# A row-tiled second attention, and a quantised network without clips and loops

### What is the reference?

```python
# second attention, per head h of 16 (x after a layer norm, kv_rope of 64 columns)
scores = einsum('bhsr,bhlr->bhsl', q_r, k_r)
attn = softmax(scores, axis=-1)
ctx_c = einsum('bhsl,bld->bhsd', attn, kv_rope)
out = einsum('bhsd,hkd->bshk', ctx_c, w_kc_kv).reshape(b, s, H * K) @ Wo.T

# second network
def _quant_input(x):
    s = 127.0 / jnp.clip(jnp.max(jnp.abs(x), axis=-1, keepdims=True), 1e-05, None)
    return jnp.clip(jnp.round(x * s), -128.0, 127.0) / s
x1, x3 = jnp.split(einsum('bsd,fd->bsf', _quant_input(x), w13), 2, axis=-1)
gated = jnp.square(relu(x1)) * x3
inner = _rmsnorm(gated, norm_w, 1e-05)
out = einsum('bsh,dh->bsd', _quant_input(inner), w2)
```

### What was edited?

Scores are computed on half the rows of the array for each head (`tile_position`), each head has a bank of its own, and keys are read without zeros. The context's matmuls alternate between the heads. The steps are written out, with another order on each engine: queries are spread over the steps, two ahead of the first. In the network the clips are left out (the quotient by the largest value stays within the bounds), the rounding offset is subtracted by ScalarE after the transposes, which are now float32, and the loops are written out, so that the statistics are read where they lie.

```diff
             def att_scores(g):
-                    mm = pe.matmul(bank[t][:, :], qT[:, j, t * P:(t + 1) * P],
-                                   kblk[:, bass.ds(b, 1), :, :].rearrange("p b h s -> p (b h s)"),
-                                   start=True, stop=True)
-                    mm.then_inc(sc_mm, 1)
+                for t in range(TB):
+                    for h in range(2):
+                        if g > 0 and t == 0:
+                            pe.wait_ge(ex2_ready, 4 * g + 2 * h - 1)
+                        rows = slice(h * CD, (h + 1) * CD)
+                        mm = pe.matmul(bank[h][:, t * S:(t + 1) * S], qT[rows, j, t * P:(t + 1) * P], kT2[rows, b, :],
+                                       start=t == 0, stop=True, tile_position=(h * CD, 0), skip_group_check=True)
+                        if t == 1:
+                            mm.then_inc(sc_mm, 1)
             def att_context(g):
-                for h in range(2):
-                    for m in range(TB):
-                        mm = pe.matmul(bank[4 + j % 2][h * CD:(h + 1) * CD, 0:S], kvb[:, m, :],
-                                       ET2[:, j % 2, h, m, :], start=m == 0, stop=m == 1,
+                for m in range(TB):
+                    for h in range(2):
+                        mm = pe.matmul(bank[4 + g % 2][h * CD:(h + 1) * CD, 0:S], kvr[:, b * TB + m, 0, :],
+                                       ET2[:, g % 2, h, m, :], start=m == 0, stop=m == 1,
                                        tile_position=(0, h * CD))
 # TensorE
-            for j in range(AH // 2):
-                att_queries(0, j, first=True)
+            att_queries(0, 0)
+            att_queries(0, 1)
+            for g in range(STEPS + 2):
+                if g >= 2:
+                    att_back_transposes(g - 2)
+                if g < STEPS:
+                    att_scores(g)
+                if (0, g + 2) in QUERY:
+                    att_queries(0, g + 2)
+                if g >= 2 and ((g - 2) // 8 + 1, (g - 2) % 8) in QUERY:
+                    att_queries((g - 2) // 8 + 1, (g - 2) % 8)
+                if g % 8 == 1 and g // 8 + 1 < B:
+                    att_ln_transposes(g // 8 + 1)
+                if g % 8 == 2 and g // 8 > 0 and g < STEPS:
+                    att_output(g // 8 - 1)
+                if g >= 2:
+                    att_context(g - 2)
 # ScalarE
-                for h in range(2):
-                    act.activation(kblk[h * CD:(h + 1) * CD, n, h, :], bank[6][h * CD:(h + 1) * CD, 0:S],
-                                   ACT.Copy).then_inc(kvT_ready, 1)
+                act.activation(kT2[:, n, :], bank[6][:, 0:S], ACT.Copy).then_inc(kvT_ready, 1)
+            for g in range(STEPS + 2):
+                if g >= 2:
+                    att_back_evac(g - 2)
+                if g < STEPS:
+                    att_exp(g, 0)
+                if (0, g + 2) in QUERY:
+                    att_query_evac(0, g + 2)
+                if g >= 2 and ((g - 2) // 8 + 1, (g - 2) % 8) in QUERY:
+                    att_query_evac((g - 2) // 8 + 1, (g - 2) % 8)
+                if g % 8 == 1 and g // 8 + 1 < B:
+                    att_ln_evac(g // 8 + 1)
+                if g < STEPS:
+                    att_exp(g, 1)
-            def ff_integers(n, g):
-                act.wait_ge(f_t2, n + 1)
-                act.activation(q2[:, g, :], tmp2[:, :], ACT.Identity, bias=unround[:, :]).then_inc(f_q2, 1)
             def ff_back_evac(n, g):
-                act.activation(q2T[:, g, 0:5 * P], trs[:, 0:5 * P], ACT.Copy).then_inc(act_step, 1)
-                act.activation(q2T[0:HID - 5 * P, g, 5 * P:6 * P], trs[0:HID - 5 * P, 5 * P:6 * P],
-                               ACT.Copy).then_inc(f_q2T, 1)
+                act.activation(q2T[:, g, 0:4 * P], bank[6][:, :], ACT.Identity, bias=unround[:, :]).then_inc(act_step, 1)
+                act.activation(q2T[:, g, 4 * P:6 * P], bank[3 * g + 2][:, 0:2 * P], ACT.Identity,
+                               bias=unround[:, :]).then_inc(f_q2T, 1)
 # TensorE: the transposes of the second quantisation
-                    mm = pe.transpose(trs[0:m, k * P:(k + 1) * P], q2[:, g, k * P:k * P + m], identh[:, :])
+                    dst = bank[6][0:m, k * P:(k + 1) * P] if k < 4 else bank[3 * g + 2][0:m, (k - 4) * P:(k - 3) * P]
+                    mm = pe.transpose(dst, tmp2[:, g, k * P:k * P + m], ident[:, :])
 # VectorE
-                    link(dve.tensor_copy(fnow[:, :], fstat[:, bass.ds(b, 1), :].rearrange("p o c -> p (o c)")), base)
-                link(to_integers(tmp1[:, :], xln[:, t, :], scl1[:, 0:1], base), base)
-                dve.tensor_scalar(q1[:, t, :], tmp1[:, :], ROUND, None, ALU.subtract).then_inc(f_q1, 1)
+                dve.tensor_scalar(tmp1[:, t, :], xln[:, t, :], scl1[:, 0:1], ROUND, ALU.mult, ALU.add).then_inc(f_q1, 1)
-                to_integers(tmp2[:, :], weighed[:, :], scl2[:, 0:1], base).then_inc(f_t2, 1)
+                dve.tensor_scalar(tmp2[:, g, :], weighed[:, :], scl2[:, 0:1], ROUND, ALU.mult, ALU.add).then_inc(f_t2, 1)
-            with dve.Fori(1, B - 1) as b:
+            for n in range(TB, NT - TB):
```

More of the change, by code:

```diff
@@ L73, with query_order @@
 SHARED = shared_order()
+STEPS = B * AH // 2
+def query_order():
+    order = [(0, 0), (0, 1)]
+    for g in range(STEPS):
+        if g + 2 < AH // 2:
+            order.append((0, g + 2))
+        if g >= 2 and (g - 2) // 8 + 1 < B:
+            order.append(((g - 2) // 8 + 1, (g - 2) % 8))
+    return {q: n + 1 for n, q in enumerate(order)}
+QUERY = query_order()
 def build(nc, a, out):
@@ L515, in _ @@
             sp.dma_start(nwb[:, :], a["nw"].partition_broadcast(P)).then_inc(ld_nw, 16)
-            with sp.Fori(0, B) as b:
+            for b in range(B):
                 for t in range(TB):
@@ L1025, in ff_in @@
                 pe.wait_ge(f_g_ready, max(n, 1) if isinstance(n, int) else n)
[L1026 to L1034, removed]
+                for u, lo, w, bk, c in ((0, 0, 512, 0, 0), (1, 0, 512, 1, 0), (0, 512, HID - 512, 2, 0),
+                                        (1, 512, HID - 512, 2, HID - 512)):
+                    if (u, bk) == (0, 2):
+                        pe.wait_ge(f_q2T, max(n, 1) if isinstance(n, int) else n)
+                    i = 0
+                    for part in range(3):
+                        for k in range(KT):
+                            mm = pe.matmul(bank[3 * g + bk][:, c:c + w], q1T[:, g, k * P:(k + 1) * P],
+                                           w13p[:, part, k, u * HID + lo:u * HID + lo + w],
+                                           start=i == 0, stop=i == 5)
+                            i += 1
                 mm.then_inc(f_a_mm, 1)
             def ff_back_transposes(n, g):
-                pe.wait_ge(f_q2, n + 1 + 1)
+                pe.wait_ge(f_t2, n + 1)
                 pe.wait_ge(f_q1T, min(n + 3, NT) if isinstance(n, int) else n + 3)
+                pe.wait_ge(f_q2T, n + 1)
                 for k in range(6):
                     m = min(P, HID - k * P)
-                    mm = pe.transpose(trs[0:m, k * P:(k + 1) * P], q2[:, g, k * P:k * P + m], identh[:, :])
+                    dst = bank[6][0:m, k * P:(k + 1) * P] if k < 4 else bank[3 * g + 2][0:m, (k - 4) * P:(k - 3) * P]
+                    mm = pe.transpose(dst, tmp2[:, g, k * P:k * P + m], ident[:, :])
                 mm.then_inc(f_q2T_mm, 1)
@@ L1053, in ff_out @@
                 mm.then_inc(f_o_mm, 1)
[L1056 to L1078, removed]
+            for g in range(STEPS + 2):
[13 more added lines that the diff above has]
+                    att_context(g - 2)
+                if g == STEPS - 3:
                     ff_in_transposes(0, 0, first=True)
-                if j == 7:
+                if g == STEPS - 1:
                     pe.wait_ge(f_q1T, 1)
@@ L1095, in _ @@
             ff_out(0, 0)
-            with pe.Fori(1, B - 1) as b:
+            for b in range(1, B - 1):
                 for t in range(TB):
@@ L1297, in att_ln_evac @@
                 act.wait_ge(l2_T_mm, b + 1)
-                act.wait_ge(q_mm, b * 8 + 1)
-                act.activation(xT3[:, :, :].rearrange("p k s -> p (k s)"), bank[6][:, :],
+                if b >= 2:
+                    act.wait_ge(q_mm, QUERY[b - 2, AH // 2 - 1] + 1)
+                act.activation(xT3[:, b % 2, :, :].rearrange("p k s -> p (k s)"), bank[7][:, :],
                                ACT.Copy).then_inc(l2_T_evac, 1)
[L1302 to L1307, removed]
@@ L1370, in _ @@
             att_ln_evac(0)
-            for j in range(AH // 2):
-                att_query_evac(0, j, first=True)
-            att_exp(0, 0, first=True)
-            att_exp(0, 1, first=True)
-            act.wait_ge(combined, 1)
-            with act.Fori(0, B - 1) as b:
-                for j in range(2, AH // 2):
-                    att_back_evac(b, j - 2)
-                    att_exp(b, j)
-                    if j == 3:
-                        att_ln_evac(b + 1)
```

(121 more changed lines are left out.)

202 lines of the change are left out of this document (64 added, 138 removed).

### What does the profiler show before the change?

How to read it: one execution, slowest core, us unless ns; L and a number is a source line. 1 busy time by engine, 2 the same in 40 slices (tenths; PEclk the granted TensorE clock), 3 DMA queues, 4 the chain that set the end, 5 groups by cost and what they waited for, 6 DMA issues and landing times.

```text
span 564.7 us, 10017 instructions
## 1 busy us (share of the span) xinstructions
PE 479.2 (85%) x3100; PEld 299.6 (53%) x3100; DVE 333.6 (59%) x987; ACT 281.0 (50%) x710; POOL 212.7 (38%) x369
## 2 busy tenths in 40 slices
PE   3897898878869989878968899899999987978886
PEld 2554555545434346556744566565666644644553
DVE  5887756577455556556603643645445487479872
ACT  1676776666342343224636563465266245244651
POOL 1576655555050445555002433333242244123221
PEclk9999999999898989899969999999999999988995
DMA  9994000000107425896500000000000000000000
GB/s 227 349 219 153 1 1 2 2 1 20 38 19 163 139 70 135 219 243 108 159 26 0 2 2 0 0 0 0 0 0 0 0 2 0 1 2 19 19 11 28
DMA packets 34568, 33.57 MB, mean 59 GB/s; under 512 B 5888, under 2 KB 32864, under 8 KB 34272
## 3 DMA queue, kind: packets, MB, share of 16 engines
q1 hardware_dynamic: 30224, 28.14, 17.8%
q0 software_dynamic: 3072, 4.33, 4.2%
q10 hardware_dynamic: 1232, 0.60, 0.5%
HBM read 26.44 MB, written 6.62 MB: 59 GB/s over the span
## 4 chain that ended last, share of the span: by engine, by line
PE 61%; DVE 14%; issue 11%; ACT 10%; POOL 1%; DMA 1%; ACTq 0%; DVEq 0%; POOLq 0%
PE bank L965 7%; PE bank L940 6%; PE bank L977 5%; PE bank L819 4%; PE bank L955 4%; PE bank L633 3%; PE bank L987 3%; PE bank L1031 3%; PE bank L709 3%; PE bank L594 2%; PE bank L843 2%; DVE work L1530 2%; PE bank L653 2%; PE bank L757 2%; PE bank L1051 2%
## 5 line engine op out<-in xcount | busy, mean ns | idle before, releaser
L2057 POOL TENSOR_SCALAR work<-work,R 128x256 f32<-128x256 f32 x128 | 59.0, 479 | 98.2 <-DVE R L1810 98.2
L1323 ACT ACTIVATE work<-bank,nmx 128x256 f32<-128x256 f32 x128 | 58.9, 472 | 50.7 <-DVE nmx L1798 50.7
L1993 POOL TENSOR_SCALAR work<-work,M 128x256 f32<-128x256 f32 x128 | 60.4, 488 | 38.8 <-DVE M L1530 38.6
L965 PE MATMUL bank<-work 128*128 (+1 forms) x128 | 60.3, 593 | 1.2 <-ACT work L1323 1.2
L1798 DVE TENSOR_REDUCE nmx<-bank 128x2 f32<-128x512 f32 x64 | 43.5, 689 | 28.1 <-PE bank L965 27.7
L1530 DVE CUSTOM_DVE_ANT_0 work<-bank,Nw 128x256 f32<-128x256 f32 x128 | 46.5, 419 | 12.8 <-PE bank L601 12.4
L1140 ACT ACTIVATE bank<-bank 128x512 f32<-128x512 f32 x64 | 34.6, 585 | 23.1 <-PE bank L601 22.9
L633 PE MATMUL bank<-ident,work 128*128 128x128 f32 x256 | 36.8, 282 | 5.7 <-issue 5.4
L977 PE MATMUL bank<-arena,kvb 128*64 128x256 f32 x256 | 34.9, 391 | 6.9 <-DVE arena L1789 6.8
L1147 ACT ACTIVATE work<-bank 128x512 f32<-128x512 f32 x64 | 35.5, 605 | 7.2 <-PE bank L633 7.2
L1789 DVE COPY arena<-bank 128x512 f32<-128x512 f32 x32 | 22.1, 691 | 27.3 <-PE bank L955 27.1
(11 more groups left out here) (221 smaller groups left out, 938.4 us busy)
## 6 DMA issues: line engine op xcount, KB each, us to landing
work<-in_wg SPq DMA_DIRECT2D x16, 176.0 KB
work<-in_wu SPq DMA_DIRECT2D x16, 176.0 KB
work<-in_wd SPq DMA_DIRECT2D x16, 176.0 KB
ysum<-eoS SPq DMA_DIRECT2D x18, 128.0 KB, 9.8
arena<-in_wq SPq DMA_DIRECT2D x1, 2048.0 KB, 10.2
arena<-in_woT SPq DMA_DIRECT2D x1, 2048.0 KB, 17.3
arena<-in_kcqT SPq DMA_DIRECT2D x1, 1536.0 KB, 21.9
Pw<-in_w13T SPq DMA_DIRECT2D x4, 352.0 KB, 6.6
```

What stands on the lines that cost most here:

```text
L965: mm = pe.matmul(bank[t][:, :], qT[:, j, t * P:(t + 1) * P], kblk[:, bass.ds(b, 1), :, :].rearrange("p b h s -> p (b h s)"), start=True, s ...
L1323: act.activation(E2[:, j % 2, t, h, :], bank[t][:, h * S:(h + 1) * S], ACT.Exp, bias=nmx[:, j % 2, t, h:h + 1], accum_out=S2[:, j % 2, t, ...
L1993: pool.tensor_scalar(L[:, i % 4, t, :], L[:, i % 4, t, :], -1.0, M[:, i % 4, t:t + 1], ALU.mult, ALU.add).then_inc(d_ready, 1)
L2057: pool.tensor_scalar(E2[:, j % 2, t, h, :], E2[:, j % 2, t, h, :], R2[:, j % 2, t, h:h + 1], 1.0, ALU.mult, ALU.mult).then_inc(en2_ready, 1)
```

### How long did it take before?

| what | value |
|---|---|
| median of 3 runs | 566.09 us (562.62 to 567.32) |
| the profiled execution: its time, its span | 566.53 us, 564.7 us |
| busy share of the span: TensorE, VectorE, ScalarE, GpSimd | 85%, 59%, 50%, 38% |
| chain that ended last: PE, DVE, issue, ACT | 61%, 14%, 11%, 10% |
| first query of the second attention starts | 290.25 us |
| a step with two queries: start of its back transposes, and of the next | 380.20 us, 385.74 us |
| mean of one exponential (128x256), in the whole kernel | 472 ns |
| TensorE busy, granted clock, 411 to 451 us (attention) | 39.39 of 40 us, 1.00 |
| TensorE, VectorE busy, granted clock, 500 to 525 us (network) | 22.23, 21.57 of 25 us, 0.86 |
| clip of 704 columns, clip of 256, subtraction of 256 (VectorE) | 0.53, 0.29, 0.29 us |
| the same tile's conversion to bf16 (ScalarE, 704 columns) | 0.88 us |

### Did it help?

New time over old: 0.9599, so faster.

The changed kernel took 544.02 us (median of 4 runs, 538.0 to 544.54); the kernel before, on the same chip, 566.71 us. The ratio is 0.9599, 95% interval 0.95 to 0.9697: faster by 4%; the medians differ by 22.7 us. The profiled execution took 544.01 us.

The account below looks back on a forecast made before the run. TensorE paced the attention before; afterwards a 4.1 us loop of scores, maxima and exponentials would hold its steps, and TensorE's 7 us per tile the network. Gains 8 + 9 + 12 = 29 us gave 537 us, range 520 to 554.

Parts of the forecast that it names:

- 8 in the attention's steps: Second attention: 32 steps, each a loop of about 4.1 us against an old average of 4.4, give about 8 us.
- 9 ahead of them: Ahead of the first attention step: six of eight queries (9.97 us in all) move away; with halved key evictions about 9 us.
- 12 in the network: Quantised network: clips, subtraction, statistics copy and a stall go, saving about 1.5 us for each of eight tiles, 12 us.
- the scores would fall from 1.88 to 0.95 us: Attention step: score matmuls cut to 256 columns on half the rows take about 0.95 us if both row groups run together.
- a loop of scores, maxima and exponentials of 4.1 us: Attention step: next scores wait for maxima and exponentials, with a query's eviction between; the loop is about 4.1 us.
- The interleaved context: Attention step: alternating the context's matmuls between heads saves perhaps 0.15 us.
- move into the steps, where TensorE now waits: Six of the eight queries ahead of the first step go into steps where TensorE waits; with key evictions about 9 us.
- the copy of 1.53 us "at the loop's turn": Network, VectorE: the statistics copy at the loop's turn, 1.53 us, goes; half of that counts per tile.
- TensorE's 7 us per tile then binds: Network: with VectorE's work cut, TensorE's 7 us sets the tile instead of 8.54 us, about 1.5 us less per tile.
- The way to the other side: Attention: float32 row groups do not overlap, loop 5.1 us, TensorE loses clock and the network's gain, 575 us; slower 0.07.

### Why the prediction came out as it did

The forecast was 537 us, 29 us less, from 8 in the attention's steps, 9 ahead of them and 12 in the network. Measured were 544.02 us; by the traces the three gains are 5.9, 7.2 and 9.0 us. Direction and order of size held; each term was too large, two steps of the reasoning were wrong, and part of the network's 9.0 us is clock.

- **The main cause.** The largest part that an experiment isolates is the row tiling: with the scores taken on all 128 rows against half-zero keys again, and all else as changed, the attention took 184.30 us instead of 176.17 and the keys 1.7 us more, 9.8 of the span's 22.5 us. Next comes the network's shorter way to its second matmul: with clips, subtraction and conversion put back, the network took 78.66 instead of 73.37 us. Of those 5.3 us, 3.3 lie between the second gate and the last, at a granted clock of 1.00 in both; part of the rest is clock, since the last tile's second matmul took 4.13 us at 0.50 in one and 2.24 at 1.00 in the other.
- **The row tiles' size.** It was said that the scores would fall from 1.88 to 0.95 us and that a loop of scores, maxima and exponentials of 4.1 us would hold the step. Scores fell to 1.06, and steps with one query take 4.16 or 4.29 us. That the 4.1 came so near is luck: TensorE was busy for all of the 41.35 us of eight such steps and an output, and without the tiles for all of 44.39 (4.63 a step), so TensorE's own work sets a step's length and not that loop. The gain is 0.47 us in a step of 4.16, not the 0.67 by which the scores fell, because the transposes ahead of the tiled matmuls and the query behind them grow by 0.09 and 0.10 us. The Trainium skill, page "TensorEngine Tiling (Array Packing)", section "Key Properties", says that a change of the tiling mode drains TensorE; these 0.09 and 0.10 us agree with that. The interleaved context was credited with 0.15 us and gave none: 1.02 us before and after.
- **The step that failed: queries "move into the steps, where TensorE now waits".** TensorE hardly waited in such steps: before the change it was busy for 39.39 of 40 us in a stretch of the attention, and a step with two queries took 5.54 us against 3.71. In four steps that hold two queries, the second stood 1.60 us behind the first one's eviction, and three of these steps took 6.86 or 6.87 us, one 6.55. With the eight queries put back ahead of the steps, 4.7 us were lost there and 8.9 us won behind. With only the second query's bank changed, three of those steps took 5.03 us and one 5.76, 6.3 us less in the four (the attention fell by 8.3, but 1.8 of that lay behind the third output, where the granted clock was 1.00 against 0.95), and the kernel 538.66 us beside 569.23 for the kernel before.
- **The 9 us ahead of the steps** were 7.2: 1.8 from the halved key evictions and 5.4 from the six queries, where six eighths of the 9.97 us would be 7.5. The two that are left take 4.62 us to the first scores: they run at a granted clock of 0.50, against 0.69 for the eight before, and the second waits 0.56 us for the first one's eviction. The saving was real but was paid again behind it: the first nine steps rose from 50.94 to 55.89 us, and the time from the first scores to them from 6.23 to 7.73.
- **The other step that failed: the copy of 1.53 us "at the loop's turn".** It was no loop's turn. The copy waited for GpSimd's multiplication. Once it was gone, the norm waited there, 1.60 us instead of 0.40; with the copy put back and the loops still written out, copy and norm took 1.48 and 0.41 us. The Trainium skill, page "SBUF — State Buffer", section "SBUF: two separate sides", says that VectorE, in a two-port mode or with two inputs in SBUF, shares a port pair with GpSimd as an exclusive lock, and that the loser blocks fully. The traces agree: the blocked operation ends 0.03 to 0.15 us behind GpSimd's. Whether these operations ran in a two-port mode no trace shows.
- **The network's size.** "TensorE's 7 us per tile then binds" was near: 7.47 us, since the float32 transposes of the next input and of the gated tile share a bank and the second set waits 0.61 us for ScalarE. The 12 us came from taking one tile's 8.54 us for all eight. From first to last gate the kernel won 6.7 us, and 3.4 of them were two groups of matmuls that in the profiled execution of before ran at a lower clock (5.43 against 3.75 us; granted clock 0.86 in that stretch). Another 1.9 us were the last tile's second matmul. With the clips put back the two groups ran at full clock, and in the run with only the copy put back one ran at 0.69, so they seem to differ from one execution to another; the last tile's low clock stood in both traces with the clips and in none of the six without.
- **What offset it.** The later steps gained more than the 0.3 us per step that a loop of 4.1 us against an average of 4.4 would give: eight steps of the second batch 5.8 us, eight of the third 7.3. Of the 5.8, 3.0 is the row tiling (44.39 us without it). The other 2.8 came with the rest of the new steps. Part of it lies in the step with the layer norm's transposes, which took 6.16 us before; TensorE stood 0.53 and 1.24 us in it:

```profile
310.26 1.09 PE L955 MATMUL bank<-ident,work 128*128 128x128 f32 x8
...
313.60 1.09 PE L977 MATMUL bank<-arena,kvb 128*64 128x256 f32 x8 [0.53 <-DVE arena L1789]
...
315.93 0.65 PE L929 MATMUL bank<-ident,xln 128*128 128x128 f32 x4 [1.24 <-DVE xln L1771]
```

Norm and transposes put back late, with one query per step kept, brought a wait of 1.17 us back and cost 0.97 us in that step. How the rest of the 2.8 us came about is not shown.
- **The way to the other side** (row groups of float32 that don't overlap, a TensorE that loses clock, 575 us) did not come: four matmuls of 256 columns took 1.06 us, against 1.73 without tiles, and the granted clock in the network was 0.98 against 0.88 before.

### What carries over to other kernels?

When work is moved off a serial stretch into a pipelined loop, look at which buffer it lands in and where its eviction stands in the other engine's order: one bank shared by two matmuls in each of four steps cost 6.3 us here, and giving the second its own bank won them back. An operation whose duration is odd for its size (6 columns, 1.5 us) may be waiting for something; here, removing it moved the wait to its neighbour. And compare runs by stretch: the part ahead of the keys, which no edit touches, took from 280.42 to 291.49 us, a difference larger than any of the effects; and look at the granted clock inside a stretch before calling its difference an effect.

### What did the runs show of the hardware that was not expected?

- Two row tiles of 64 rows made four float32 matmuls of 256 columns 1.06 us instead of 1.73, a factor of 1.6 and not 2, and the full-array work on both sides grew by 0.09 and 0.10 us (start to start).
- For the column tiles of the context, the order of issue made no difference: both heads in turn, or one head's two matmuls ahead of the other's, 1.02 us each.
- A VectorE copy of six columns took 0.16 us ahead of GpSimd's multiplication and 1.48 us when that had begun.
